# Value projection moved behind the third tile's scores, transposed rows written by ScalarE, second layernorm one group later

**Profiler page.** The page is one execution under the profiler, slowest core; times in us unless marked ns, Lnnn a source line. Parts: engine busy times, 40 slices in busy tenths (PEclk is TensorE's granted clock), DMA queues, the critical chain, the costliest instruction groups (busy, mean ns, idle before and its releaser), DMA issues. The chain is left out here.

```text
span 663.4 us, 20006 instructions
## 1 busy us (share of the span) xinstructions
PE 582.2 (88%) x6820; PEld 461.7 (70%) x6822; DVE 437.8 (66%) x1422; ACT 362.0 (55%) x827; POOL 333.9 (50%) x371
## 2 busy tenths in 40 slices
PE   3773789889899889899889978999999999999994
PEld 2553655556565566565566656689998999999993
DVE  5874455867667776667776545765564777777772
ACT  1550276666766656766666743543443456655662
POOL 7440651434334434344433011277775488888885
PEclk9996899999999999999999998999999999999997
DMA  7760552022022221122211033976653355555543
GB/s 197 223 182 6 142 142 66 18 81 60 24 82 80 79 79 43 37 80 79 79 40 40 1 97 99 349 217 181 178 163 108 81 71 66 75 68 68 72 59 29
DMA packets 95649, 63.69 MB, mean 96 GB/s; under 512 B 7267, under 2 KB 86836, under 8 KB 95348
## 3 DMA queue, kind: packets, MB, share of 16 engines
q1 hardware_dynamic: 80756, 49.17, 26.9%
q0 software_dynamic: 12464, 9.19, 9.9%
q10 hardware_dynamic: 2384, 4.74, 1.9%
HBM read 36.23 MB, written 26.85 MB: 95 GB/s over the span
## 5 line engine op out<-in xcount | busy, mean ns | idle before, releaser
L1184 POOL DMA_INDIRECT out<-ysb,number x71 | 113.4, 1597 | 34.1 <-issue 21.3
L1218 ACT ACTIVATE hT<-pair,w1b 128x128 f32<-128x128 f32 x284 | 81.2, 368 | 61.1 <-PE pair L1473 61.1
L723 ACT ACTIVATE pt<-pair 128x1024 f32<-128x1024 f32 x64 | 65.7, 1026 | 61.4 <-PE pair L923 61.3
L775 DVE TENSOR_REDUCE nmx<-spair 128x16 bf16<-128x1024 f32 x64 | 78.2, 1221 | 10.4 <-PE spair L895 8.3
L1178 POOL DMA_INDIRECT xs_dram<-xh,slot x64 | 64.3, 1004 | 37.5 <-issue 19.2
L659 POOL TENSOR_TENSOR veb<-mvb,eps 128x4 f32<-128x4 f32 x16 | 3.2, 200 | 144.6 <-DVE mvb L850 144.6
L1459 PE MATMUL bank<-w,hT 128*128 x568 | 75.3, 276 | 0.6 <-DVE yb L1364 0.4
L1473 PE MATMUL pair<-xsT,w1b 128*128 128x128 f32 x568 | 75.0, 275 | 0.0
L911 PE MATMUL pair<-qm,km 64*128 64x256 f32 x512 | 72.6, 402 | 0.0
L1459 PEld LDWEIGHTS bank<-w,hT 128*128 128x128 f32 x568 | 69.1, 192 | 1.2 <-issue 1.2
L1473 PEld LDWEIGHTS pair<-xsT,w1b 128*128 128x128 f32 x568 | 69.1, 192 | 0.0
(11 more groups left out here) (217 smaller groups left out, 1190.2 us busy)
## 6 DMA issues: line engine op xcount, KB each, us to landing
xin<-in_x SPq DMA_DIRECT2D x32, 256.0 KB, 3.6
xs_dram<-blank SPq DMA_DIRECT2D x18, 260.0 KB, 3.9
xsl<-xs_dram SPq DMA_DIRECT2D x36, 130.0 KB, 2.3
cin<-in_ctx SPq DMA_DIRECT2D x16, 256.0 KB, 3.4
x_dram<-x SPq DMA_DIRECT2D x16, 256.0 KB, 2.3
xt_dram<-x2nT SPq DMA_DIRECT2D x16, 256.0 KB, 2.1
xg<-xt_dram SPq DMA_DIRECT2D x16, 256.0 KB, 3.3
x2g<-x_dram SPq DMA_DIRECT2D x16, 256.0 KB, 3.7
```

The lines of the kernel that those rows point to most:

```text
L723: nc.scalar.activation(pt[:, q].rearrange("p r b c -> p (r b c)"), pair[:].rearrange("p r c -> p (r c)"), ACT.Exp).then_inc(e_exp, 1)
L775: nc.vector.tensor_reduce(nmx[:, t % 2, :, 0:8], spair[:].rearrange("p r (n k) -> p r n k", k=L), AX.X, ALU.max, negate=True).then_inc(d_m ...
L1184: pool.indirect_dma_start(out, bass.IndirectOffsetOnAxis(ap=number[:, v % YB:v % YB + 1], axis=0), ysb[:, v % YB], None, compute_op=ALU.ad ...
L1218: last = nc.scalar.activation(hT[:, k, j], pair[:, k, j * P:(j + 1) * P], ACT.Gelu, bias=w1b[:, 2 * par + k, FF + j:FF + j + 1])
```

**Old kernel.**

- median of 3 executions: 665.54 us (665.24 to 670.87)
- the profiled execution, its own time: 665.33 us
- span of the profiled execution: 663.4 us
- mean granted TensorE clock: 0.977
- TensorE matmul (PE) busy: 582.2 us, 88%
- VectorE (DVE) busy: 437.8 us, 66%
- ScalarE (ACT) busy: 362.0 us, 55%
- GpSimd (POOL) busy: 333.9 us, 50%

**Reference program.**

```python
h, dh = (HEADS, d // HEADS)            # 16 heads of 8, d = 128
xn = _ln(x, ln1_g, ln1_b)
qkv = xn @ Wqkv + bqkv
q, k, v = jnp.split(qkv, 3, axis=-1)
...
scores = jnp.einsum('bqhd,bkhd->bhqk', q, k) / jnp.sqrt(jnp.float32(dh))
attn = jax.nn.softmax(scores, axis=-1)
ctx = jnp.einsum('bhqk,bkhd->bqhd', attn, v).reshape(b, s, d)
x = x + ctx @ Wo + bo
xn2 = _ln(x, ln2_g, ln2_b)
xt = xn2.reshape(b * s, d)
probs = jax.nn.softmax(xt @ gate_w, axis=-1)
...
```

**Modification.** Five moves, all in `attention`:

1. The value projection leaves tile 1, where it stood behind the two transposes, for tile 2, between the scores for the maxima and the weighted sums.
2. `xnT` is written by a ScalarE activation with scale and bias, between the exponential and the copy of the sums, and no longer by VectorE.
3. In `turn` the transpose of the attention output comes ahead of the transpose of the maxima.
4. The second layernorm's statistics move from tile 2 to tile 3, behind that tile's maxima. The four normalised rows are written a group later, two at tile 0 and two at tile 1, each behind the maxima. The last groups keep the earlier places.
5. On GpSimd the inverse deviation of the second layernorm and the copy into `xh2` are a group later too, so that `xh` and `x3` of the next rows no longer stand behind a wait for the statistics of this group.

The diff, cut to its core:

```diff
 @block.gpsimd
+            def inverse(m):
+                wait(pool, d_stb, m + 1)
+                wait(pool, d_xh2, m)
+                pool.tensor_tensor(veb[:], mvb[:, :, 1], eps[:], ALU.add).then_inc(p_b, 1)
+                wait(pool, p_b, m + 1)
+                pool.tensor_tensor(rsb[:], veb[:], nhalf[:], ALU.pow).then_inc(p_rsb, 1)
+            def keep_rows(m, buf):
+                wait(pool, d_xh2, m + 1)
+                pool.tensor_copy(xh2[:, bass.ds(m * GT, GT), 0:D], xh2s[:, buf]).then_inc(p_xh2, 1)
...
                     pool.tensor_tensor(x2[:, par], xin[:, par], xag[:, par], ALU.add).then_inc(p_x2, 1)
+                if valid(g - 2, NG - 2):
+                    inverse(g - 2)
...
-                if valid(g - 1):
-                    wait(pool, d_stb, g)
-                    wait(pool, d_xh2, g - 1)
-                    pool.tensor_tensor(veb[:], mvb[:, :, 1], eps[:], ALU.add).then_inc(p_b, 1)
-                    wait(pool, p_b, g)
-                    pool.tensor_tensor(rsb[:], veb[:], nhalf[:], ALU.pow).then_inc(p_rsb, 1)
...
-                if valid(g - 1):
-                    wait(pool, d_xh2, g)
-                    pool.tensor_copy(xh2[:, bass.ds((g - 1) * GT, GT), 0:D], xh2s[:, o]).then_inc(p_xh2, 1)
+                if valid(g - 2, NG - 2):
+                    keep_rows(g - 2, par)
...
 @block.scalar
                                              pair[:].rearrange("p r c -> p (r c)"), ACT.Exp).then_inc(e_exp, 1)
+                    if t == 0 and valid(g + 1):
+                        wait(act, t_b, g + 2)
+                        wait(act, t_v, g)
+                        nc.scalar.activation(xnT[:, o], g1[:], ACT.Identity, bias=cols[:, C_B1:C_B1 + 1],
+                                             scale=cols[:, C_G1:C_G1 + 1]).then_inc(e_xn, 1)
 @block.vector
-                    if t == 0:
-                        if valid(g + 1):
-                            wait(dve, t_b, g + 2)
-                            wait(dve, t_v, g)
-                            nc.vector.tensor_scalar(xnT[:, o], g1[:], cols[:, C_G1:C_G1 + 1],
-                                                    cols[:, C_B1:C_B1 + 1], ALU.mult, ALU.add).then_inc(d_xnT, 1)
...
+                    if t == 1 and valid(g - 2, NG - 2):
+                        second_rows(g - 2, par, 2, GT).then_inc(d_xh2, 1)
...
+                    if t == 0 and valid(g - 2, NG - 2):
+                        second_rows(g - 2, par, 0, 2)
...
-                        (bn_stats and bn_aggr of group g - 1, at t == 2)
+                    if t == (2 if isinstance(g, int) and g >= NG - 1 else 3) and valid(g - 1):
+                        second_moments(g - 1)
...
-                    if t == 3 and valid(g - 1):
-                        wait(dve, p_rsb, g)
-                        wait(dve, t_b2, g - 2)
-                        wait(dve, p_xh2, g - 2)
-                        for i in range(GT):
-                            last = nc.vector.tensor_scalar(xh2s[:, o, i], x3[:, (g - 1) * GT + i, :],
-                                                           mvb[:, i, 0:1], rsb[:, i:i + 1], ALU.subtract, ALU.mult)
-                        last.then_inc(d_xh2, 1)
+                    if t == 3 and isinstance(g, int) and g - 1 in (NG - 2, NG - 1):
+                        second_rows(g - 1, o, 0, GT).then_inc(d_xh2, 1)
 @block.tensor, turn
+                    if valid(T - 1, NT):
+                        wait(pe, d_ctx, T, NT)
+                        last = nc.tensor.transpose(cps, ctx[:, (t - 1) % 2], ident[:])
                     if valid(T + 2, NT):
                         wait(pe, d_max, T + 3, NT)
                         last = nc.tensor.transpose(mps, nmx[:, t % 2].rearrange("p r w -> p (r w)"), identb[:])
-                    if valid(T - 1, NT):
-                        wait(pe, d_ctx, T, NT)
-                        last = nc.tensor.transpose(cps, ctx[:, (t - 1) % 2], ident[:])
                     last.then_inc(t_m, 1)
 @block.tensor, step (ahead of weighted)
+                    if t == 2 and valid(g + 1):
+                        wait(pe, e_qm, g + 2)
+                        for i in range(GT):
+                            last = nc.tensor.matmul(g0[:, i * P:(i + 1) * P], xnT[:, o, i * P:(i + 1) * P], wv[:],
+                                                    start=True, stop=True)
+                        last.then_inc(t_v, 1)
...
 (behind turn)
-                    if t == 1 and valid(g + 1):
-                        wait(pe, e_qm, g + 2)
-                        for i in range(GT):
-                            last = nc.tensor.matmul(g0[:, i * P:(i + 1) * P], xnT[:, o, i * P:(i + 1) * P], wv[:],
-                                                    start=True, stop=True)
-                        last.then_inc(t_v, 1)
```

More of the change, by code:

```diff
@@ L566, in attention @@
     t_s, t_m, t_st, t_pv, t_tk, e_pv = (sem(n) for n in ("t_s", "t_m", "t_st", "t_pv", "t_tk", "e_pv"))
-    e_qm, e_km, e_x2n, e_vb, e_exp, e_mt, e_ct = (
-        sem("e_" + n) for n in "qm km x2n vb exp mt ct".split())
-    (d_c, d_max, d_rd, d_ctx, d_xnT, d_x3, d_bsb, d_stb, d_xh2, d_bs, d_st,
+    e_qm, e_km, e_x2n, e_vb, e_exp, e_mt, e_ct, e_xn = (
+        sem("e_" + n) for n in "qm km x2n vb exp mt ct xn".split())
+    (d_c, d_max, d_rd, d_ctx, d_x3, d_bsb, d_stb, d_xh2, d_bs, d_st,
      d_x1, d_lg) = (sem("d_" + n) for n in
-                    "c max rd ctx xnT x3 bsb stb xh2 bs st x1 lg".split())
+                    "c max rd ctx x3 bsb stb xh2 bs st x1 lg".split())
     p_c, p_b, p_rsb, p_r, p_xh, p_x3, p_xh2 = (sem("p_" + n) for n in "c b rsb r xh x3 xh2".split())
@@ L669, in step @@
                                        ALU.add).then_inc(p_x3, 1)
-                if valid(g - 1):
-                    wait(pool, d_xh2, g)
-                    pool.tensor_copy(xh2[:, bass.ds((g - 1) * GT, GT), 0:D], xh2s[:, o]).then_inc(p_xh2, 1)
+                if valid(g - 2, NG - 2):
+                    keep_rows(g - 2, par)
+                if isinstance(g, int) and g - 1 in (NG - 2, NG - 1):
+                    inverse(g - 1)
+                    keep_rows(g - 1, o)
             groups(pool, step, FIRST, LAST, LO, HI)
@@ L782, in keep_logits, with second_moments, second_rows @@
                                       src.rearrange("p (t e) -> p t e", t=GT)).then_inc(d_lg, 1)
+            def second_moments(m):
+                wait(dve, d_x3, m + 1)
+                settle(nc.vector, idle[:, 0:1])
+                for i in range(GT):
+                    last = nc.vector.bn_stats(st6b[:, i], x3[:, m * GT + i, :])
+                last.then_inc(d_bsb, 1)
+                wait(dve, d_bsb, m + 1)
+                settle(nc.vector, idle[:, 0:1])
+                for i in range(GT):
+                    last = nc.vector.bn_aggr(mvb[:, i], st6b[:, i])
+                last.then_inc(d_stb, 1)
+            def second_rows(m, buf, lo, hi):
+                wait(dve, p_rsb, m + 1)
+                wait(dve, t_b2, m - 1)
+                wait(dve, p_xh2, m - 1)
+                for i in range(lo, hi):
+                    last = nc.vector.tensor_scalar(xh2s[:, buf, i], x3[:, m * GT + i, :],
+                                                   mvb[:, i, 0:1], rsb[:, i:i + 1], ALU.subtract, ALU.mult)
+                return last
             def normalise(T, t):
@@ L841, in step @@
                                                 ALU.add).then_inc(d_x3, 1)
-                        wait(dve, d_x3, g)
-                        settle(nc.vector, idle[:, 0:1])
-                        for i in range(GT):
[L845 to L848, removed]
-                        for i in range(GT):
-                            last = nc.vector.bn_aggr(mvb[:, i], st6b[:, i])
-                        last.then_inc(d_stb, 1)
+                    if t == (2 if isinstance(g, int) and g >= NG - 1 else 3) and valid(g - 1):
+                        second_moments(g - 1)
                     if t == 3 and isinstance(g, int) and g == NG:
                         keep_logits(g - 3)
-                    if t == 3 and valid(g - 1):
-                        wait(dve, p_rsb, g)
-                        wait(dve, t_b2, g - 2)
-                        wait(dve, p_xh2, g - 2)
-                        for i in range(GT):
-                            last = nc.vector.tensor_scalar(xh2s[:, o, i], x3[:, (g - 1) * GT + i, :],
-                                                           mvb[:, i, 0:1], rsb[:, i:i + 1], ALU.subtract, ALU.mult)
-                        last.then_inc(d_xh2, 1)
+                    if t == 3 and isinstance(g, int) and g - 1 in (NG - 2, NG - 1):
+                        second_rows(g - 1, o, 0, GT).then_inc(d_xh2, 1)
                     if t == 3 and isinstance(g, int) and g - 2 in (NG - 2, NG - 1):
@@ L985, in step @@
                     if filling and t == 2:
-                        warm(4, cd)
+                        warm(2, cd)
                     if filling and t == 3:
@@ L1005, in step @@
```

(12 more changed lines are left out.)

**Forecast.** TensorE's waits in attention bound the gain at about 27 us; 0.5 (xnT) + 0.9 (maxima) - 0.4 (copy of sums) = 1.0 us a group, 16 us over 16 groups, 14.5 after filling and draining: 651.0 us, range 642 to 661.

**Effect.** The edit saved 3.6% of the run time.

The changed kernel took 643.91 us (median of 4 executions, 642.95 to 645.12), and the kernel before, timed beside it, 667.63 us (median of 4, 665.24 to 670.87; three of these four gave the 665.54 us that stood ahead of the prediction). The ratio is 0.9643 with a 95% interval of 0.9589 to 0.9696: faster by 3.6%.

The account below looks back on a forecast made before the run.

Parts of the forecast that it names:

- The bound: Attention stage: TensorE sets the pace; only its waits for maxima and xnT, 1.72 us a group, about 27 us, can be won.
- The main cause: xnT: Tile 0: xnT, written by ScalarE, is there near 226.6, as soon as the two transposes are done; 0.5 us a group.
- The maxima: Waits for VectorE's maxima in each group: about 0.9 us of 1.21 us a group expected back.
- the output transpose inside the wait: Transposes of a tile: that of the attention output runs while TensorE waits for the maxima; no size of its own.
- the value projection filling tile 2: Tile 2: the value projection's 1.10 us fills TensorE's wait for the maxima; no gain of its own given.
- VectorE's layernorm work out of the way at tile 3: Tile 3: VectorE's second-layernorm work no longer delays the maxima; no size of its own.
- What was given back: Tile 2: by-token transposes wait for ScalarE's copy of the sums, which stands behind query and key copies; some 0.4 us.
- The sum: Attention stage: net 0.5 + 0.9 - 0.4 = 1.0 us a group, 16 us over 16 groups.
- filling and draining: First and last groups of the attention stage: a little of the 16 us is lost there, leaving 14.5 us.
- The rival: Attention stage: ScalarE becomes the pacer, 1 us a group lost net, 682 us; slower by over 1% given 0.05.

**Why the prediction held, and which terms of its sum did not.**

The change made the kernel 3.6% faster: 643.91 us against 667.63 us. The forecast was 651.0 us with a range of 642 to 661, so the time lies inside, near its fast end. The gain was forecast at 14.5 us and came out at 23.7 us by the medians, and at 22.3 us by the spans of the two profiled executions, 20.3 us of them in the attention stage.

A group of four tiles, tile 0 to tile 3, is the unit of the sum, and a tile is measured from the start of its scores to the start of the next tile's. The attention stage is measured from its first scores to its last.

**The bound.** The prediction said that TensorE sets the pace of the attention stage and that only its waits can be won. The runs bear this out: the stage fell from 309.0 to 288.7 us with the same TensorE instructions in it, and a move that was put back alone changed its own tiles and the others by 0.04 us a tile at most. The most to be won, about 27 us, was added up from the list of waits, which showed the wait for xnT shorter than it was, as follows.

**The main cause: xnT.** The transposed rows `xnT`, written by ScalarE in place of VectorE, were given 0.5 us a group. With this move alone undone in the changed kernel tile 0 grew from 4.81 to 5.46 us, 0.65 us a group, and the stage by 9.7 us; made alone in the kernel before, it brought 9.5 us. That is about half of the stage's gain. On VectorE the pass stood behind 1.2 us of maxima, and the query projection stood behind the pass. On ScalarE it runs while VectorE does the maxima. This term was mis-sized by the way the wait was read: the list of waits says 0.51 us, counted from the modelled end of the transpose before it, but the next matmul can start well before that end. In the kernel before, the query projection starts 0.75 us after the start of that transpose, and 0.12 us after it with `xnT` on ScalarE alone, though the transpose is shown as 0.28 us long. The Trainium skill, in Perfetto Trace Analysis, section "Per-instruction lifecycle: what the profiler-reported window actually captures", says that TensorE's reported end is an estimate from the instruction's size and a delay of SBUF. The traces agree, by these 0.12 us between starts against 0.28 us of duration.

**The maxima.** The prediction expected 0.9 of 1.21 us a group from three moves together: the output transpose inside the wait, the value projection filling tile 2, and VectorE's layernorm work out of the way at tile 3. The first of the three failed. With the order of the two transposes put back alone the stage took 288.9 us against 288.7, and the query projection started at the same place in the tile to 0.01 us, because behind the late maxima the output transpose takes only the 0.07 us between its start and that of the transpose before it. A small wait for the maxima is still there at tile 0 of the changed kernel, 1.7 us over ten groups, in the list of waits on the side of the weight load. The second layernorm's statistics behind the maxima of tile 3 brought 4.96 - 4.55 = 0.41 us a group, and with them alone put back the stage was 5.4 us longer. They had delayed both the maxima and the normalised output that the weighted sums wait for. The value projection brought about 0.2 us net, 3.3 us of the stage, with the new wait of the next paragraph already taken off. Together the maxima gave back 1.25 - 0.65 + 0.34 = 0.94 us a group. That this is so near the forecast 0.9 is partly luck: one of its three parts was worth nothing, and none of them had been given a size of its own.

**What was given back.** The prediction said that tile 2's by-token transposes would wait some 0.4 us for ScalarE's copy of the sums. They start 223.77 - 222.36 = 1.41 us after the scores, against 214.57 - 213.50 = 1.07 us at tile 0: 0.34 us. So most of what the value projection filled at tile 2, 0.34 + 0.23 = 0.57 us a group, went into this new wait.

**The sum.** Predicted 1.0 us a group; measured 20.03 - 18.78 = 1.25 us, or 20 us over 16 groups against the forecast's 16. The prediction also took off 1.5 us for filling and draining, and no such loss showed: the first four groups together went from 157.67 - 82.83 = 74.8 us to 152.56 - 83.07 = 69.5 us, which is no less a group than later. In two of them the rows of the second layernorm, written a group later, saved 0.5 us each at tile 0, which the prediction did not foresee. The other 2 us of the span lie behind the stage's drain, where the program is the same, and some 1.4 us of them are the clock's: the first 32 matmuls of the shared branch took 6.66 us before and 5.22 us after, with a granted clock of 0.65 and 0.82 over the 9 us there.

**The rival** was ScalarE as the new pacer, at 682 us. It did not come about: ScalarE is busy for 207.06 of 288 us in the stage, 72%, where TensorE is for 98%, and TensorE waits for its copy of the sums 0.28 us a group by the list of waits.

**What to carry to other kernels.**

Where one engine sets the pace, split the stage into slots by the start-to-start times of one of its repeated instructions, and compare slot by slot; this told apart moves of 0.2, 0.4 and 0.65 us in a group of 20 us, with a scatter of mostly some hundredths between the full groups, while whole executions scattered by several microseconds. Look at the first groups as well as at a full one: 1 us of this gain lay there alone. Price a wait from start to start against a place where nothing is waited for, since the list showed 0.51 us here for a wait that cost 0.65. A short pass that stands behind a long one of the same engine and ahead of the pacing engine's next work is worth moving to an engine that is free just then, even at the same duration (0.80 us on VectorE, 0.78 us on ScalarE). Changing the order of two short instructions around a wait had at most the time between their starts to win here, 0.07 us, not their duration of 0.28.

**What the hardware showed that was not expected.**

TensorE's granted clock behind the attention stage differs between executions in which the engine did the same before. The kernel with the order of the two transposes put back had the same attention stage as the changed kernel, and waits of the same length in the drain after it (0.44, 0.65 and 1.16 us in both), yet its span was 645.9 us against 641.1. By windows over the 20 us behind the last scores (columns as in the windows above: busy us of PE, PEld, DVE, ACT, POOL, then the granted clock, the DMA share and GB/s), the changed kernel first, then that one:

```profile
371.10:391.00 19.90, 15.18 (x158) 11.02 (x157) 8.46 (x41) 9.06 (x16) 4.24 (x7) 1.00 0.16 54
```

```profile
370.90:391.00 20.10, 16.73 (x136) 12.08 (x136) 8.01 (x39) 7.02 (x13) 4.09 (x7) 0.69 0.12 41
```

The same two matmuls and the start of the next stage in each, in the same order:

```profile
384.36 1.10 PE L1057 MATMUL spair<-xg,rw 128*128 128x512 f32 x2
...
391.28 5.22 PE L1436 MATMUL spair<-rw,hs 128*128 128x128 f32 x32 [0.74 <-PEq L580]
```

```profile
388.13 2.06 PE L1057 MATMUL spair<-xg,rw 128*128 128x512 f32 x2
...
396.26 3.91 PE L1436 MATMUL spair<-rw,hs 128*128 128x128 f32 x21 [0.71 <-PEq L580]
```

At full clock the pair took 1.10 us, and 2.06 us at the lower of the two levels, 1.2 against 2.4 GHz; from the last scores to the next stage it took 396.26 - 370.90 = 25.4 us against 391.28 - 371.06 = 20.2 us. That is 5.2 us, more than most of the single moves are worth. The order of the transposes does not force it: other executions of that same kernel took from 642.36 us at a mean clock of 0.976 to 649.59 us at 0.966. The same stretch took 20.2 us in the profiled executions of the kernels before and after, and 23.7 us (with xnT back on VectorE) or 25.3 to 25.4 us (the other five) in those of the six experiments, at a granted clock of 0.98 and 0.99 in the first two and of 0.72 to 0.78 in the six. So the median whole time of the order put back is 3.9 us above the changed kernel's, for 0.2 us of the stage. The Trainium skill, in TensorE: Matmul & The Clock Gate, section "What's actually happening", names the two levels, and says that the number of matmuls that run at the lower one at a kernel's start varies between runs of one kernel. Here the variation is in the middle of the kernel. Why the clock fell in one execution and not in another was not found out.

The profiled pair has a smaller difference of the same kind. In windows of 9 us right behind the start of the shared branch, the kernel before first:

```profile
411.00:420.00 9.00, 8.74 (x42) 7.92 (x43) 5.13 (x10) 3.39 (x4) 0.00 (x0) 0.65 0.85 274
```

```profile
391.00:400.00 9.00, 8.57 (x46) 7.08 (x48) 6.51 (x13) 4.08 (x5) 0.00 (x0) 0.82 0.84 274
```

The drain ahead of these windows took the same in both, 411.26 - 391.07 = 20.2 us before and 391.28 - 371.06 = 20.2 us after. Then the first 32 matmuls of the shared branch took 6.66 us before and 5.22 us after:

```profile
411.26 6.66 PE L1413 MATMUL spair<-rw,hs 128*128 128x128 f32 x32 [0.71 <-PEq L580]
```

By the granted clocks beside them, some 1.4 of the 2 us that the span lost outside the attention stage are the clock's.

The rows of the second layernorm took longer on VectorE beside a long pass of GpSimd. In the changed kernel two of them took 0.57 us at tile 0, where GpSimd had only passes of four columns, and two took 1.32 us at tile 1, beside its `xh`:

```profile
218.26 0.57 DVE L819 TENSOR_SCALAR xh2s<-x,mvb,rsb 128x128 f32 x2
...
222.77 1.32 DVE L819 TENSOR_SCALAR xh2s<-x,mvb,rsb 128x128 f32 x2
222.94 1.07 POOL L675 TENSOR_TENSOR xh<-x,r 128x512 f32<-128x512 f32 x1 [1.30 <-DVE x L849]
```

Half of the rows now avoid that: all 64 took 37.9 us before and 27.5 us after. With the 12.8 us of the `xnT` passes, which left VectorE, that is the most of why its busy time fell by 20.8 us. In the full groups the time saved on the rows did not lie on the path.
